# Moving work of the attention stage between VectorE, ScalarE, GpSimd and an accumulating DMA

## The diff under test

Five things move in the attention stage.

- The low part of the normalised tokens is computed by VectorE straight from the PSUM bank, and no longer by GpSimd from a copy; the copy by ScalarE goes, and the next transposes wait for the low part.
- The sum of the two retrieval products is made by VectorE. One buffer serves for the products.
- Rounding of the phase is done by ScalarE. Its step now has sines, hyperbolic tangents, rounding, square and normalisation in that order.
- GpSimd starts each step after the retrieval sum of unit u - 2. It forms x + xn + constant in place in the buffer of x, with two scalings and one addition, and makes the two reciprocal roots. The shift is made by VectorE.
- That base is stored early by SyncE, and the buffer is reloaded after the store has landed. VectorE only scales the projected rows, into a buffer of their own, and GpSimd issues a DMA that adds them to the stored rows.

```diff
-                if has(s, 2, UNITS - 6):
-                    xb = 2 * k + (m - 2) // 4
-                    sp.wait_ge(base1_done, 8 * k + m - 1)
-                    load_x(xb + 2, ((m - 2) // 4) % 2, (m - 2) % 4)
-                if m % 2 == 0 and has(s, 8, UNITS + 7):
-                    h_b, j = 2 * k + (m - 8) // 4, ((m - 8) // 2) % 2
-                    sp.wait_ge(final_done, 4 * (4 * k + (m - 8) // 2) + 4)
-                    sp.dma_start(out_tiles[h_b][:, TPH * j:TPH * j + TPH, :],
-                                 base_sb[:, ((m - 8) // 4) % 2, TPH * j:TPH * j + TPH, :]).then_inc(out_out[j], 16)
+                if has(s, 0, UNITS):
+                    sp.wait_ge(base_done, u + 1)
+                    settle(sp, sp_passed)
+                    sp.dma_start(out_tiles[b][:, 2 * (m % 4):2 * (m % 4) + 2], x_sb[:, slot, 2 * (m % 4):2 * (m % 4) + 2]
+                                 ).then_inc(base_out[m % 2], 16)
+                if has(s, 1, UNITS + 1):
+                    mq = (m - 1) % 8
+                    sp.wait_ge(base_out[mq % 2], 16 * (4 * k + (m - 1) // 2) + 16)
+                    settle(sp, sp_passed)
+                    if has(s, 1, UNITS - 7):
+                        load_x(2 * k + (m - 1) // 4 + 2, mq // 4, mq % 4)
...
-                    wait(pe, hi_done, q + 4)
+                    wait(pe, lo_done, q + 4)
...
-                if has(s, -3, PAIRS + 1):
-                    qslot = (mq // 4 + 1) % 2
-                    if mq % 4 == 0:
-                        wait(act, xn_out[qslot], 16 * (k + ((m - 1) // 4 + 1) // 2))
-                    wait(act, base1_done, u - 4)
-                    wait(act, shift_done, q + 5)
-                    for t in range(2):
-                        nc.scalar.activation(xn_sb[:, qslot, 2 * (mq % 4) + t, 0:D],
-                                             x_sb[:, qslot, 2 * (mq % 4) + t, :], ACT.Identity,
-                                             bias=shift[:, mq % 2, t:t + 1], scale=rstd[:, mq % 2, t:t + 1]
-                                             ).then_inc(xn_done, 1)
-                if has(s, 0, UNITS):
-                    wait(act, frac_done, u - 1)
-                    for n, (bank, ready) in enumerate(((ps[0], k_mm), (ps[1], q_mm))):
-                        act.wait_ge(ready, u + 1)
-                        nc.scalar.activation(tanhs[:, m % 2, n, :], bank[:, :], ACT.Tanh,
-                                             bias=kq_bias[:, n, f:f + 1]).then_inc(tanh_done, 1)
                 if has(s, 1, UNITS + 1):
                     p = (m - 1) % 2
                     wait(act, frac_done, u)
...
+                if has(s, 0, UNITS):
+                    for n, (bank, ready) in enumerate(((ps[0], k_mm), (ps[1], q_mm))):
+                        act.wait_ge(ready, u + 1)
+                        nc.scalar.activation(tanhs[:, m % 2, n, :], bank[:, :], ACT.Tanh,
+                                             bias=kq_bias[:, n, f:f + 1]).then_inc(tanh_done, 1)
+                    if s is not None and s < 1:
+                        act.wait_ge(fold_done, 4)
+                    act.wait_ge(tanh_done, 2 * u + 2)
+                    nc.scalar.activation(whole[:, :], tanhs[:, m % 2].rearrange("p n t -> p (n t)"), ACT.Identity,
+                                         bias=round_col[:, 0:1], scale=turns[:, f:f + 1]).then_inc(whole_done, 1)
...
                 first = m % 2 == 0
+                if has(s, -3, PAIRS + 1):
+                    qslot = (mq // 4 + 1) % 2
+                    if mq % 4 == 0:
+                        wait(act, xn_out[qslot], 16 * (k + ((m - 1) // 4 + 1) // 2))
+                    wait(act, shift_done, q + 5)
+                    for t in range(2):
+                        nc.scalar.activation(xn_sb[:, qslot, 2 * (mq % 4) + t, 0:D],
+                                             x_sb[:, qslot, 2 * (mq % 4) + t, :], ACT.Identity,
+                                             bias=shift[:, (mq + 4) % 8, t:t + 1], scale=rstd[:, mq % 2, t:t + 1]
+                                             ).then_inc(xn_done, 1)
                 if has(s, 4, UNITS + 4):
                     h, mh = 4 * k + (m - (4 if first else 5)) // 2, ((m - (4 if first else 5)) // 2) % 2
-                    wait(act, final_done, 4 * h - (6 if first else 4))
+                    wait(act, norm_done, 4 * h - (6 if first else 4))
...
-                    wait(act, lo_done, q + 3)
-                    both = ps[4][:, :].rearrange("p (c d) -> p c d", c=2)
-                    nc.scalar.activation(xn_stage[:, mq % 2], both, ACT.Copy).then_inc(stage_done, 1)
-
-                    nc.scalar.activation(xn_hi[:, mq // 2 % 2, :, mq % 2 * D:(mq % 2 + 1) * D], both, ACT.Copy
+                    nc.scalar.activation(xn_hi[:, mq // 2 % 2, :, mq % 2 * D:(mq % 2 + 1) * D],
+                                         ps[4][:, :].rearrange("p (c d) -> p c d", c=2), ACT.Copy
                                          ).then_inc(hi_done, 1)
...
+            def rest_of_pair(q, mq):
+                place = (slice(None), mq // 2 % 2, slice(None), slice(mq % 2 * D, (mq % 2 + 1) * D))
+                wait(dve, hi_done, q + 1)
+                nc.vector.tensor_tensor(xn_lo[place], ps[4][:, :].rearrange("p (c d) -> p c d", c=2),
+                                        xn_hi[place].bitcast(F32), ALU.subtract).then_inc(lo_done, 1)
+
...
 
...
-                def final(t):
-
-                    mf = m - (7 if first else 8)
-                    mh = (mf // 2) % 2
-                    row = base_sb[:, (mf // 4) % 2, TPH * mh + t, :]
-                    nc.vector.scalar_tensor_tensor(out=row, in0=proj[:, mh, t, 0:D],
-                                                   scalar=rstd2[:, mh, t:t + 1], in1=row,
-                                                   op0=ALU.mult, op1=ALU.add).then_inc(final_done, 1)
-
+                if has_shift:
+                    ring = (m + 3) % 8
+                    wait(dve, rstd_done, u + 4)
+                    nc.vector.scalar_tensor_tensor(out=shift[:, ring, :], in0=mv[:, (m + 1) % 2, :, 0], scalar=-1.0,
+                                                   in1=rstd[:, (m + 1) % 2, :], op0=ALU.mult, op1=ALU.mult
+                                                   ).then_inc(shift_done, 1)
+                    wait(dve, base_done, u - 4)
+                    nc.vector.tensor_scalar(rstd_plus[:, ring, :], rstd[:, (m + 1) % 2, :], 1.0, None, ALU.add
+                                            ).then_inc(plus_done, 1)
+                if has_lo:
+                    rest_of_pair(u + 2, (m + 2) % 8)
                 if has_pair:
                     wait(dve, x_in[slot][m % 4], 16 * (k + (m // 4 + 1) // 2) + 16)
                     for t in range(2):
                         nc.vector.bn_stats(bn[:, m % 2, t, :], x_sb[:, slot, 2 * (m % 4) + t, :]).then_inc(bn_done, 1)
-                if has_unit:
-                    if s == 1:
-                        wait(dve, frac_done, 1)
-                    wait(dve, tanh_done, 2 * u + 2)
-                    nc.vector.tensor_scalar(whole[:, :], both, turns[:, f:f + 1], ROUND, ALU.mult, ALU.add
-                                            ).then_inc(whole_done, 1)
-                if has_pair:
-                    wait(dve, shift_done, u + 3)
-                    dve.wait_ge(bn_done, BN0 + 2 * u + 10)
-                    settle(dve, dve_passed)
-                    for t in range(2):
-                        nc.vector.bn_aggr(mv[:, m % 2, t, :], bn[:, m % 2, t, :]).then_inc(mv_done, 1)
-                if has_unit:
-                    wait(dve, trig_done, 2 * u - 2)
-                    dve.wait_ge(whole_done, u + 1)
-                    nc.vector.scalar_tensor_tensor(
-                        out=frac[:, m % 2].rearrange("p n t -> p (n t)"), in0=both, scalar=turns[:, f:f + 1],
-                        in1=whole[:, :].bitcast(I16).rearrange("p (t w) -> p t w", w=2)[:, :, 0],
-                        op0=ALU.mult, op1=ALU.subtract).then_inc(frac_done, 1)
-                if has_final:
-                    if first:
-                        wait(dve, base_done, 8 * k + m - 5)
-                        wait(dve, rstd2_done, 4 * k + (m - 7) // 2 + 1)
-                    final(0 if first else 2)
                 if has_stats:
                     h, mh = 4 * k + (m - 6) // 2, ((m - 6) // 2) % 2
                     total, total_sq = proj[:, mh, :, D], proj[:, mh, :, D + 1]
                     wait(dve, proj_done, 4 * h + 4)
                     nc.vector.scalar_tensor_tensor(out=m_sq[:, :], in0=total, scalar=1.0 / (D * D), in1=total,
                                                    op0=ALU.mult, op1=ALU.mult).then_inc(msq_done, 1)
+                if has_pair:
+                    dve.wait_ge(bn_done, BN0 + 2 * u + 10)
+                    settle(dve, dve_passed)
+                    for t in range(2):
+                        nc.vector.bn_aggr(mv[:, m % 2, t, :], bn[:, m % 2, t, :]).then_inc(mv_done, 1)
```

(139 more changed lines are left out.)

21 lines of the change are left out of this document (12 added, 9 removed).

## The computation

```python
xn = (x - mean(x)) / sqrt(var(x) + 1e-5)              # x: [16, 1024, 256]
k, v, q = xn @ Wk.T + bk, xn @ Wv.T + bv, xn @ Wq.T + bq
kp = tanh(k @ Wkp.T + bkp) * phase_scale
qp = tanh(q @ Wqp.T + bqp) * phase_scale
mem_r, mem_i = [cumsum of v*cos(kp), v*sin(kp) within chunks of 64 tokens]
retr = (mem_r * cos(qp) + mem_i * sin(qp)) / sqrt(256)
attn = xn + layernorm(retr, ln_g, ln_b) @ Wo.T + bo
# expert part: 8 experts, each takes the 128 tokens of a sequence with the highest gate
gate = sigmoid(xn @ Wr.T)
ids = top_k(gate, 128)                                 # per sequence and expert
Q, K, V = split(xn[ids] @ Wqkv[e]); rotate Q and K by position; causal softmax attention
out = x + attn + scatter_add(ids, (A @ V) * gate[ids] @ Wfo[e])
```

## The kernel as it stood

| | |
|---|---|
| Median time | 1360.63 us |
| Span of the profiled execution | 1358.0 us |
| VectorE busy | 1154.3 us (85%) |
| GpSimd busy | 1029.4 us (76%) |
| TensorE matmuls busy | 955.6 us (70%) |
| ScalarE busy | 723.7 us (53%) |

### Its profile

One profiled execution on the slowest core, in us unless ns is written; L12 is line 12 of the kernel. 1 busy time (PEld: TensorE's weight loads), 2 busy tenths in 40 slices (PEclk: granted clock), 3 DMA queues, 4 the chain that ended last, 5 costly groups with the idle time before them and its releaser, 6 DMA issues. The chain is left out here.

```text
span 1358.0 us, 18831 instructions
## 1 busy us (share of the span) xinstructions
PE 955.6 (70%) x4926; PEld 781.9 (58%) x4926; DVE 1154.3 (85%) x2347; ACT 723.7 (53%) x1723; POOL 1029.4 (76%) x877
## 2 busy tenths in 40 slices
PE   5796868778686868678786620088777777777775
PEld 4575656566565656566565510076666666666664
DVE  3879999999999999999999899967667676676664
ACT  3676666666565666666575410045454454454443
POOL 3799989898998989899998610057777777777776
PEclk8888888878788888888788765589999999999998
DMA  5122132212212221221222150035555454554554
GB/s 153 32 67 84 41 99 82 73 65 84 89 40 98 82 98 40 97 83 42 89 83 76 64 170 0 0 77 87 87 86 88 83 90 84 86 88 83 89 89 61
DMA packets 85890, 105.53 MB, mean 78 GB/s; under 512 B 8777, under 2 KB 78946, under 8 KB 85858
## 3 DMA queue, kind: packets, MB, share of 16 engines
q0 software_dynamic: 26624, 39.86, 17.3%
q1 hardware_dynamic: 59234, 65.30, 14.7%
HBM read 47.47 MB, written 57.67 MB: 77 GB/s over the span
## 5 line engine op out<-in xcount | busy, mean ns | idle before, releaser
L380 PE MATMUL bank<-xn_split,w_split 128*128 128x512 f32 x1152 | 355.5, 469 | 168.3 <-POOL xn_split L870 154.8
L380 PEld LDWEIGHTS bank<-xn_split,w_split 128*128 128x128 f32 x1152 | 258.3, 231 | 240.9 <-issue 130.8
L945 POOL DMA_INDIRECT out_x<-trig,ids_out x128 | 204.0, 1594 | 63.9 <-DVE trig L843 37.4
L930 POOL DMA_INDIRECT trig<-xn_rows,ids_in x128 | 128.1, 1000 | 58.5 <-issue 29.4
L437 PE MATMUL bank<-xn_split,w_split 128*128 (+1 forms) x768 | 169.2, 356 | 0.2 <-ACT retr_sq L563 0.2
L510 ACT ACTIVATE row_area<-x_sb,shift,rstd 128x256 f32<-128x256 f32 x128 | 70.0, 594 | 177.3 <-POOL shift L884 177.3
L410 PE MATMUL bank<-wo_c,retr 128*128 128x257 f32 x512 | 143.6, 404 | 10.8 <-ACT proj L541 10.8
L691 DVE TENSOR_TENSOR_SCAN w_nat<-restart,bound 128x1024 f32<-128x1024 f32 x64 | 146.7, 2292 | 1.2
L893 POOL TENSOR_TENSOR base_sb<-x_sb,row_area 128x512 f32<-128x512 f32 x64 | 142.4, 2224 | 0.0
L569 ACT ACTIVATE w_split<-bank 128x256 fp32r<-128x256 f32 x128 | 49.0, 383 | 161.4 <-PE bank L460 161.4
L437 PEld LDWEIGHTS bank<-xn_split,w_split 128*128 128x128 f32 x768 | 130.5, 191 | 0.7 <-ACT retr_sq L563 0.6
(11 more groups left out here) (126 smaller groups left out, 2432.5 us busy)
## 6 DMA issues: line engine op xcount, KB each, us to landing
xn_rows<-row_area SPq DMA_DIRECT2D x16, 1408.0 KB, 6.6
x_sb<-in_L_attn_x SPq DMA_DIRECT2D x64, 256.0 KB, 2.8
out_x<-base_sb SPq DMA_DIRECT2D x32, 512.0 KB, 3.5
row_area<-in_L_ffn_Wqkv SPq DMA_DIRECT2D x8, 384.0 KB, 8.3
trig<-xn_rows,ids_in POOLq DMA_INDIRECT x128, 3.0
out_x<-trig,ids_out POOLq DMA_INDIRECT x128, 3.8
logit_rows<-lg_sb SPq DMA_DIRECT2D x64, 16.0 KB
frac<-logit_rows SPq DMA_DIRECT2D x2, 512.0 KB, 3.9
```

The source lines that it names most:

```text
L380: mm = pe.matmul(bank[:, :], w_split[:, n, c, wp, f * P:(f + 1) * P], part[:, j, c, :], start=(g + c == 0), stop=(g + c == 3))
L930: nc.gpsimd.indirect_dma_start(out=xg[:, g, :], out_offset=None, in_=xn_rows, in_offset=bass.IndirectOffsetOnAxis(ap=ids_in[:, m:m + 1].bi ...
L945: nc.gpsimd.indirect_dma_start(out=out_rows, out_offset=bass.IndirectOffsetOnAxis(ap=ids_out[:, m:m + 1].bitcast(U32), axis=0), in_=xp[:, ...
```

## Measured

The kernel now needs 1.8% more time.

The changed kernel takes 1385.26 us (1383.64 to 1385.32, four runs), against 1360.78 us for the kernel before in the same comparison: a ratio of 1.0183, 95% interval 1.0169 to 1.0198. It is slower by 24.5 us.

A forecast was written before the change was run, and what follows sets the result against it. VectorE was taken to bound the attention stage at 11.58 us per unit; 11.6 - 4.3 + 2.1 = 9.4 us, held to about 10.2 by TensorE's tie to ScalarE, gave 88 us less: 1272 us, range 1232 to 1322.

The forecast's parts named there:

- the whole expected gain of 88 us: Attention stage: a unit falls from 11.58 to about 10.2 us, 63 x 1.4 = 88 us less in all.
- What VectorE loses and gains: VectorE per attention unit: 4.3 us taken off, 2.1 us added, from 11.6 us to 9.4 us.
- the whole 1.1 us: VectorE's product of memory and sine falls back by 1.1 us with GpSimd kept to the step's first part.
- GpSimd stops mattering: Attention stage: GpSimd, busy 222.07 of 240 us before, loses its slow additions and no longer matters; no size of its own.
- order ties it to ScalarE: TensorE needs about 8.9 us per unit and is tied to ScalarE, so about 10.2 us per unit is expected.
- The rounding on ScalarE: ScalarE trades a 0.58 us copy for a rounding of about 1.1 us and reaches some 8 us per unit.
- The strongest way to the other side: Stores and gate delay GpSimd's reciprocal root; VectorE, TensorE, ScalarE wait on each other: 11.7 us per unit, 1368 us; slower 0.07.

## Afterwards

### Why the prediction was wrong

The prediction was 1272 us, a unit of 10.2 us; the measured time was 1385.26 us, a unit of 11.97 us.

**Main cause.** The changed order of ScalarE's step closes a ring with TensorE, a chain of operations in which each waits for the one before and the last releases the first again. ScalarE normalises the next pair of tiles only after sines, tangents, rounding and square (7.5 us from the high part to the end of the normalisation). TensorE's transposes wait for it (171 us between 60 and 780 us), its projection stands behind the transposes, and ScalarE's evacuations, for which it waits 229 us, and its next high part stand behind the projection. With the normalisation moved between sines and tangents, and nothing else changed, the kernel took 1248.62 us; with TensorE's projection put ahead of its transposes instead, 1216.84 us. Both do the same work as the kernel of 1385.26 us, so either change of order alone takes off 137 or 168 us. Each is more than the whole expected gain of 88 us.

**What VectorE loses and gains: right.** The forecast was 9.4 us of VectorE per unit, counted down from a VectorE that was taken as busy for the whole 11.6 us (it was busy for 11.3). From 60 to 780 us it is busy (183.92 + 191.98 + 171.66) / 720 of 11.97 us, 9.1 us; the fraction had fallen too, from 1.67 to 1.29 us, which had no term. With the ring cut by TensorE's order a unit took 9.31 us, close to that forecast. The product of memory and sine fell to 1.225 us from 2.3 us as forecast. Here the Trainium skill, "GPSIMD Engine Reference", Specifications, says that GpSimd shares its SBUF interfaces with VectorE, with contention for VectorE instructions that have two SBUF inputs; the trace agrees, 2.3 us beside GpSimd and 1.225 us without. The prediction put the whole 1.1 us down to the gate, GpSimd's wait for the retrieval sum at the start of its step. That is too much: with the gate taken away the product took 1.604 us on the mean, so the gate accounts for 0.4 us of it. The rest goes with what GpSimd still does beside the product: 54 of the 62 products read from the kernel before ran beside a GpSimd addition (2.2 to 2.3 us), and without the gate 20 of 59 did (2.1 us), 32 beside a scaling (1.3 to 1.4 us).

**"GpSimd stops mattering": right for this kernel.** With GpSimd's gate left away the kernel took 1383.05 us, and with the accumulating store left out 1384.84 us. With both in place and only TensorE's order changed it took 1216.84 us.

**The step that failed: from busy time to unit time.** The 10.2 us per unit stand 0.8 us above the 9.4 us of VectorE, and the reason given for them is that TensorE's "order ties it to ScalarE". The tie was named and never laid out. Measured, a unit took 11.97 us, 2.9 us above VectorE's 9.1. A sum along it, in one slow turn, is 7.5 us on ScalarE up to the end of the normalisation, 4.9 us of transposes and projection on TensorE, and 0.8 us of evacuation and logits: 13.2 us, with 11.97 us as the mean of the stage. The prediction had sines, tangents and rounding in a row on ScalarE and the fraction waiting for them. That wait was there, 62.8 us in 57 times between 60 and 780 us, on a VectorE that had room. The normalisation behind them, and the transposes and the projection that wait for it, had no term: in the turn from 600.08 us TensorE has been idle for 3.1 us when the normalisation ends. No engine was saturated after the change: VectorE was busy for 9.1 of 11.97 us, TensorE for 9.1 and ScalarE for 8.1, and the chain through the last two set the time. The Trainium skill, "Perfetto Trace Analysis", Identifying the Most-Contended Engine, advises to find the engine with the highest occupancy and optimise it first. By that rule, relieving VectorE should have paid; the trace shows where it doesn't carry, VectorE falling from 230.26 to 183.92 us of 240 while the stage grew by 24.6 us. Relieving VectorE did pay as soon as the ring was cut, at 1216.84 us.

**The rounding on ScalarE: priced by its size only.** I counted it as 1.1 us more on ScalarE, which was to reach 8 us per unit and so had room. It took 1.24 us, and it stood in the ring: with the rounding alone back on VectorE the kernel took 1271.84 us, 113 us less, or 1.77 us per unit. With the square of 0.61 us moved by one place, behind the normalisation, it took 1322.94 us, 62 us less. Both gave more than their length.

**What made the ring dearer than its parts: TensorE's clock.** In the changed kernel 36 of 57 passages from transposes to projection ran at a granted clock of 0.60 to 0.65 and took 4.7 to 5.1 us, the other 21 ran at 1.00 and took 3.2 us. The slow ones followed 2.2 to 3.6 us of idle TensorE, the fast ones 1.8 to 3.15 us. With the rounding on VectorE the mean of a projection matmul fell from 502 to 412 ns, and with the square moved to 444 ns. That the clock is the reason for the surplus is argued from these matmul durations; no run held the clock while it changed the ring. The mean clock was no lower than in the kernel before, 0.87 against 0.85. What changed is where it is low: the mean of a product matmul fell from 470 to 427 ns, and that of a projection matmul, in the ring, rose from 394 to 502 ns.

**The strongest way to the other side was the wrong one.** I named the accumulating stores and the gate with 1368 us. The time did go that way, and engines did wait on each other in every unit as I wrote, but neither the stores nor the gate made them: without the one the kernel took 1384.84 us, without the other 1383.05 us. An order that makes two half-idle engines alternate wasn't among the ways I priced.

**Still open.** How the 137 us divide between waiting and clock; the 36 slow passages in 57 put the clock's part of the ring at an estimated 1.1 us per unit, about 70 us in 64 units. Which other order would suit VectorE, which is busy for 233.17 of 240 us again in the kernel with the projection ahead. What the gate and the stores are worth in that kernel.

### What to carry to other kernels

When a diff changes the order of an engine's step, lay out each ring through two engines and add its durations, whatever the engines' busy shares say: an order that puts a producer's operation last can cost more than the saved work brings, as it did here. Two large waits that point at each other in the profile (here ScalarE for the projection, TensorE for the normalisation) point to such a ring, and a cheap trial is to swap two independent pieces on either engine. Work moved to an engine with room is free only outside such a ring.

### What the runs showed of the hardware

An operation taken out of a ring gave back more than its own length: 1.77 us for 1.24 us of rounding, 0.99 us for 0.61 us of square. After 3.5 to 3.6 us of waiting TensorE's next passage ran at a granted clock of 0.60 to 0.65 in all 20 cases and took 4.75 us or more for transposes and projection instead of 3.2 us; after 2.9 to 3.15 us it did so in 14 of 22, after 2.22 and 2.25 us both times, and after 1.77 to 2.17 us in none of 13. The mean clock of 300 to 550 us was 0.87 in the changed kernel and 0.97 with the rounding on VectorE.

A 128x1024 product of two tiles in SBUF took 1.22 us on VectorE with no operation of GpSimd beside it, 1.3 to 1.4 us beside GpSimd's scaling by two scalars, and 2.1 us beside its addition of two tiles. GpSimd's operations were slowed as well, the scaling from 552 to 1735 ns on the mean.

Extra accumulating stores, which raised the DMA share of the stage from 0.24 to 0.35, changed the time by 0.4 us, inside the spread of the runs.
